# Where the causal mask enters the score banks: three mask products on TensorE, or one ScalarE write with the scores added to it

## What was changed

The mask becomes a float32 tile. ScalarE copies it into all three banks in one instruction (128x768), right after it has copied pT out of them; for the first row it does so before the first step ends, after three dummy products on TensorE have written the banks once. The three mask products of each row go; the score products accumulate onto what ScalarE wrote, and wait for it (`mask_set`) where they waited for the pT copy. Each head's transpose is told which of the two in a bank is the first. The warming products at the start go to another bank.

```diff
--- before.py
+++ after.py
@@ -125,7 +125,7 @@
         coef_b = sb("coef_b", [T, D])
         ident = sb("ident", [128, 128])
         ident_b = sb("ident_b", [128, 128], bf16)
-        causal = sb("causal", [128, 2 * T], bf16)
+        causal = sb("causal", [128, 2 * T])
         warm_sb = sb("warm_sb", [128, WARM], bf16)
         half_neg = sb("half_neg", [T, 1])
         eps_sb = sb("eps_sb", [T, 1])
@@ -229,6 +229,8 @@
         qk_done = sem("qk_done")
         qkT_ps = sem("qkT_ps")
         qkT_done = sem("qkT_done")
+        s_opened = sem("s_opened")
+        mask_set = sem("mask_set")
         s_ps = sem("s_ps")
         max_done = sem("max_done")
         p_done = sem("p_done")
@@ -462,6 +464,10 @@
                     dst, first, w = coef_b[:, :], 0, D
                 act.copy(dst, ps_c[n % 2][:, first:first + w]).then_inc(coef_done, 1)
 
+            def set_mask():
+
+                act.copy(s_all, causal[:, :].unsqueeze(1).to_broadcast([T, HPB, 2 * T])).then_inc(mask_set, 1)
+
             def exponentials(b, slots):
 
                 for h in slots:
@@ -530,6 +536,9 @@
                     if b >= 1:
                         act.wait_ge(pv_ps, b)
                     act.copy(pT[:, :].rearrange("p (j n) -> p j n", j=HPB), s_all).then_inc(pT_done, 1)
+                    if b + 1 < B:
+                        act.wait_ge(pT_done, b + 1)
+                        set_mask()
                 for m in HID_ACT["inverse"].get(t, ()):
                     gelu(0, m)
                 if is_row(t, NORM2):
@@ -543,6 +552,10 @@
 
             def between(t):
 
+                if t == TOKENS:
+                    act.wait_ge(consts_done, 3)
+                    act.wait_ge(s_opened, 1)
+                    set_mask()
                 if t in PREFILL:
                     prefill(PREFILL[t])
                 for n in SPLIT_STEPS.get(t, ()):
@@ -789,7 +802,7 @@
 
 
                 for _ in range(n):
-                    pe.matmul(s_bank[2][:, 0:WARM], warm_sb[:, 0:128], warm_sb[:, :], start=True, stop=True)
+                    pe.matmul(ps_x[:, 0:WARM], warm_sb[:, 0:128], warm_sb[:, :], start=True, stop=True)
 
             pe.wait_ge(warm_set, 1)
             keep_busy(WARM_START)
@@ -833,6 +846,9 @@
 
             pe.wait_ge(consts_done, 3)
             pe.wait_ge(wqkv_done, 4)
+            for j in range(HPB):
+                mm = pe.matmul(s_bank[j][:, 0:2 * T], warm_sb[:, 0:128], warm_sb[:, 0:2 * T], start=True, stop=True)
+            mm.then_inc(s_opened, 1)
 
             pe.matmul(ps_v[:, 2 * T:3 * T], ident_b[:, :], ident_b[:, :], start=True, stop=True)
 
@@ -873,15 +889,13 @@
 
                     b = t - SCORE
                     pe.wait_ge(qkT_done, b + 1)
-                    if b >= 1:
-                        pe.wait_ge(pT_done, b)
-                    for j in range(HPB):
-                        pe.matmul(s_bank[j][:, 0:2 * T], ident_b[:, :], causal[:, :], start=True, stop=False)
+                    pe.wait_ge(mask_set, b + 1)
                     for c in range(2):
                         for j in range(HPB):
                             part = slice(j * HD, (j + 1) * HD)
                             mm = pe.matmul(s_bank[j][:, c * T:(c + 1) * T], qkT[part, c * T:(c + 1) * T],
-                                           qkT[part, (2 + c) * T:(3 + c) * T], start=False, stop=(c == 1))
+                                           qkT[part, (2 + c) * T:(3 + c) * T], start=False, stop=True,
+                                           skip_group_check=True)
                     mm.then_inc(s_ps, 1)
                 if is_row(t, VALUES):
 
@@ -956,8 +970,9 @@
                     for h in range(HEADS):
                         if h in (0, 4):
                             pe.wait_ge(p_done, 2 * b + 1 + h // 4)
-                        mm = pe.transpose(s_bank[h // 2][:, (h % 2) * T:(h % 2 + 1) * T],
-                                          p[:, h * T:(h + 1) * T], ident[:, :])
+                        mm = pe.matmul(s_bank[h // 2][:, (h % 2) * T:(h % 2 + 1) * T], p[:, h * T:(h + 1) * T],
+                                       ident[:, :], start=(h % 2 == 0), stop=True, is_transpose=True,
+                                       skip_group_check=True)
                     mm.then_inc(pT_ps, 1)
 
             def result(g, m, rows=range(GROUP)):
```

## What the kernel has to compute

```python
# x: (16, 128) token ids; D = 192, 6 heads of 32, hidden 768; float32
h = layernorm(tok_table[x] + seg_table[seg] + pos_table) * gamma + beta
q, k, v = (split_heads(layernorm(h) @ A @ W) for A, W in ((qA, qB), (kA, kB), (vA, vB)))
q, k = q * cos + rot(q) * sin, k * cos + rot(k) * sin
att = einsum('bhqd,bhkd->bhqk', q, k) / sqrt(32)
att = softmax(where(tril(ones((128, 128))), att, -inf))
h = h + merge_heads(einsum('bhqk,bhkd->bhqd', att, v)) @ o_w
h = h + new_gelu(layernorm(h) @ W0.T + b0) @ W1.T + b1     # W0, W1: weights times a table of coefficients
```

## The kernel as it stood

| | us |
|---|---|
| median of 3 runs | 210.48 (210.35 to 213.78) |
| the profiled execution | 210.03, its span 208.2 |
| TensorE busy | 188.5 (91%) |
| VectorE busy | 142.2 (68%) |
| ScalarE busy | 116.4 (56%) |
| GpSimd busy | 104.4 (50%) |
| chain that ended last, by engine | PE 44%, ACT 16%, POOL 15%, DVE 13%, issue 10% |

### One profiled run, no edit

One profiled execution on the slowest core, in us unless ns is written; L12 is line 12 of the kernel. 1 busy time (PEld: TensorE's weight loads), 2 busy tenths in 40 slices (PEclk: granted clock), 3 DMA queues, 4 the chain that ended last, 5 costly groups with the idle time before them and its releaser, 6 DMA issues.

```text
span 208.2 us, 4009 instructions
## 1 busy us (share of the span) xinstructions
PE 188.5 (91%) x1301; PEld 135.3 (65%) x1301; DVE 142.2 (68%) x384; ACT 116.4 (56%) x366; POOL 104.4 (50%) x187
## 2 busy tenths in 40 slices
PE   7988967999899999999999898869889999999874
PEld 5745634566566656665666566548568998989774
DVE  3777061578877977797778676854488688587762
ACT  2556255368766966786687579875862322232100
POOL 7668162557777787768743947764232104003300
PEclk9999597699999999999999999999999999999999
DMA  5275101011011101110100000000000002020021
GB/s 159 77 205 134 15 2 19 0 20 24 1 21 19 19 6 19 19 20 2 19 3 0 5 3 0 0 0 3 0 0 3 2 2 76 0 79 0 0 94 57
DMA packets 6502, 5.86 MB, mean 28 GB/s; under 512 B 841, under 2 KB 6105, under 8 KB 6482
## 3 DMA queue, kind: packets, MB, share of 16 engines
q1 hardware_dynamic: 4194, 3.65, 5.9%
q0 software_dynamic: 1920, 1.57, 5.1%
q10 hardware_dynamic: 368, 0.39, 0.7%
HBM read 4.03 MB, written 1.57 MB: 27 GB/s over the span
## 4 chain that ended last, share of the span: by engine, by line
PE 44%; ACT 16%; POOL 15%; DVE 13%; issue 10%; POOLq 0%; DVEq 0%; ACTq 0%
POOL rstd L342 8%; PE ps_qkv L843 7%; PE ps_s L970 6%; PE ps_x L843 4%; PE ps_s L792 4%; ACT x L541 4%; PE ps_qkv L861 3%; POOL ve L340 3%; PE ps_s L972 3%; ACT p L468 3%; DVE oT L646 2%; ACT v_sb L487 2%; PE ps_pv L970 2%; POOL nbias L402 2%; ACT x2T L497 2%
## 5 line engine op out<-in xcount | busy, mean ns | idle before, releaser
L468 ACT ACTIVATE p<-ps_s,nmax 128x128 f32<-128x128 f32 x96 | 33.9, 380 | 0.0
L342 POOL TENSOR_TENSOR rstd<-ve,half_neg 128x1 f32<-128x1 f32 x48 | 28.4, 592 | 3.9 <-POOL ve L340 0.2
L610 DVE SCALAR_TENSOR_TENSOR cos_part<-ps_qkv,rstd,rope_sb 128x384 f32<-128x384 f32 x16 | 9.9, 617 | 25.9 <-PE ps_qkv L865 25.9
L417 POOL TENSOR_TENSOR H<-H,b 128x768 f32<-128x768 f32 x4 | 8.0, 2010 | 37.0 <-PE ps_pv L972 37.0
L329 POOL DMA_INDIRECT H<-in_tok_table,ids_seg_sb x16 | 24.2, 1512 | 4.4 <-issue 2.8
L367 POOL TENSOR_TENSOR qk<-cos_part,sin_part 128x384 f32<-128x384 f32 x16 | 16.0, 999 | 20.3 <-DVE sin_part L612 20.3
L970 PE MATMUL ps_s<-w_parts,hT_hi 128*128 128x384 f32 x72 | 21.9, 357 | 2.2 <-DVE hT_lo L741 1.3
L861 PE MATMUL ps_qkv<-wqkv,x1T 128*128 128x288 f32 x64 | 20.6, 448 | 2.2 <-ACT coef_b L463 1.4
L541 ACT ACTIVATE x<-H,nbias,rstd 128x192 f32<-128x192 f32 x16 | 8.8, 547 | 23.8 <-POOL nbias L402 23.8
L741 DVE TENSOR_TENSOR hT_lo<-h_act,hT_hi 128x512 fp32r<-128x512 f32 x24 | 21.2, 882 | 0.8
L468 ACT ACTIVATION_READ_ACCUMULATOR p<-ps_s,nmax 128x1 f32 x96 | 21.0, 219 | 0.0
(11 more groups left out here) (134 smaller groups left out, 446.4 us busy)
## 6 DMA issues: line engine op xcount, KB each, us to landing
out<-H SPq DMA_DIRECT2D x3, 384.0 KB, 2.6
w<-in_w_proj SPq DMA_DIRECT2D x1, 576.0 KB
rows_sb<-in_rows_in SPq DMA_DIRECT2D x2, 192.0 KB, 4.2
w<-in_w_fc SPq DMA_DIRECT2D x1, 384.0 KB
w<-in_w_fc SPq DMA_DIRECT2D x2, 192.0 KB
out<-H SPq DMA_DIRECT2D x4, 96.0 KB, 1.6
H<-in_tok_table,ids_seg_sb POOLq DMA_INDIRECT x16, 3.6
proj_sb<-in_qkv_low_rank ACTq DMA_DIRECT2D x2, 108.0 KB, 3.3
```

Source lines behind the costliest of these rows:

```text
L342: pool.tensor_tensor(rstd[k][b % 2][:, :], ve[k][:, :], half_neg[:, :], ALU.pow)\
L468: e = act.activation(p[:, h * T:(h + 1) * T], s_bank[h // 2][:, (h % 2) * T:(h % 2 + 1) * T], ACT.Exp, bias=nmax[:, h:h + 1], accum_out=rs ...
```

## Timing with the edit

Change in run time: +1.2%.

The changed kernel took 212.95 us (median of 4 runs, 212.86 to 213.11), the kernel before 210.82 us over 4 runs: a ratio of 1.012, 95% interval 1.0086 to 1.0155. At that ratio it is slower by 2.5 us of 210.5. Some launches of a kernel run slower at a lower granted clock: the medians include them and the ratios leave them out, so a ratio need not be the quotient of two medians. The profiled execution took 213.11 us with a span of 211.3 us, against 210.03 and 208.2, so the two traces differ by 3.1 us. The mean granted TensorE clock was 0.943 in all four runs; in the profiled run before it was 0.966.

A forecast was written before the change was run, and what follows sets the result against it. The middle was taken as bound by GpSimd's small statistics, ScalarE's normalisation and VectorE's ordered work, so unchanged; the ends summed +0.85 - 0.75 + 0.4 + 0.15 = about +0.6 us, giving 211.1 us, range 209.6 to 213.0.

The forecast's parts named there:

- The middle steps: Steps of about 7.1 us: mask products off the chain, the 0.80 us write fits ScalarE's idle time; no change.
- The write in step 1: ScalarE's mask write ahead of the prefill and last coefficient copies, for which TensorE waits: adds about 0.85 us.
- The dummy products at the start: Three dummy products on TensorE at the kernel's start: add 0.1 to 0.2 us.
- The products saved in step 2: At low clock the mask products delay scores and the maxima wait for TensorE; removing them gives back 0.75 us.
- Step 16: TensorE waits 0.85 to 0.9 us longer for the mask and saves 0.42 us of products: +0.4 us.
- the strongest way to a slower end: Long mask write or low clock costs 0.3 us or more in each of 15 steps: about 215.5 us; slower, 8%.

## Looking back

### Why the prediction was right about the middle and wrong about the ends

The prediction was 211.1 us in a range of 209.6 to 213.0 us. The time, 212.95 us, lies just inside, but the change forecast was +0.6 us and the measured one +2.5 us (ratio 1.012, 1.0086 to 1.0155).

**The main cause.** The middle steps did not change. The change costs time at the two ends of the pipeline, where TensorE has no other work to put into a wait: it waits for ScalarE's mask write in step 1, and in step 16 it loses its full clock.

In step 1 the write of 0.80 us stands in front of a prefill and two coefficient copies that TensorE needs before it may go on. It moved the next projection from +0.68 to +1.53 us against the trace before. With that one write put behind those copies, the ratio to the kernel before fell from 1.012 to 1.0062, and five of seven runs at a clock of 0.941 to 0.943 took 211.78 to 211.97 us, where the changed kernel took 212.86 to 213.11 (the other two: 212.62 and 212.92). In a pair of kernels whose idle time was filled with products of zeros, the same move took TensorE's idle time ahead of that projection from 1.44 to 0.58 us.

In step 16 the scores wait 1.82 us instead of 0.98 and three products are gone, the clock then falls to half, and the step takes 1.6 us longer, of the 3.1 us between the two traces. With 14 products of zeros put into that wait, and the wait left as it was, seven of 12 runs took 211.14 to 211.30 us, and the ratio fell to 1.0052. The wait is not the only thing that can bring the fall: with the products taken out and no mask write at all the step lost 1.6 us too, and with the products kept and a ScalarE copy of the same shape (0.83 us) added it lost 1.5 us.

By the ratios each place is worth about half of the loss. They come from different sets of runs, and their intervals of about 0.35% to either side overlap at the edges with that of the changed kernel, so the halves are rough.

**The middle steps: right.** It was argued that the mask products are not on the path of the middle steps, and that the write fits into ScalarE's idle time there. The period is 7.10 us before and after, and also with the products taken out alone, the write took the 0.80 us that were expected, and the normalisation behind it still waited 0.80 us for GpSimd.

**The write in step 1: right as far as it went.** Predicted +0.85 us; it measured 1.53 - 0.68 = 0.85. The dummy products at the start were given 0.1 to 0.2 us and moved the first projection by 0.16 (13.48 instead of 13.32 us). What was left out is the rest of the 0.68 us that stand ahead of the write: 0.27 are there before the exponentials of step 1, and about 0.4 come from six transposes at the lower clock (1.54 us instead of 1.14), since the clock fell near 30.1 us where it had fallen near 33.5.

**The products saved in step 2: the step that failed.** It was said that 0.75 us come back there, because the trace before showed the maxima waiting for TensorE. The maxima did gain it (from +1.53 to +0.77 us), but it did not reach the next pT copy, which is 1.46 us late. TensorE's transposes right behind also wait for ScalarE's copy of the values, which follows the projections and was 1.53 us late; they came 1.03 us late. The later and longer low clock, which lasted to about 43.8 us instead of 40.3, took the rest. The prediction took the clock of this stretch as given, where its start and end moved. With the products taken out alone, with no mask at all, the kernel took 211.6 us against 210.17, ratio 1.0053 (1.002 to 1.0085), not faster. Beside the write their removal is worth something: with that copy added and the products kept, the ratio was 1.0213 (1.0189 to 1.0236), and with write and removal together 1.012.

**Step 16: the mechanism failed, not only a size.** Predicted was +0.4 us, as 0.85 to 0.9 us of added wait less 0.42 us of products. The wait grew by 0.84 us, as said, but was not what cost: with products of zeros put into it, from one pT copy to the next this step took 8.00 us, as in the kernel before, with 14 of them, and 7.99 us with three. The exponentials behind it were held by other work and started with no further lag. What cost 1.6 us was the fall of the clock that followed, from 142.8 to 146.2 us. The prediction had named low clock as the strongest way to a slower end, but as a thing of every step; it came in the first steps and in step 16 only.

The clock explains a good part, not all. The kernel before itself took 209.78 to 210.09 us in the runs with a clock near 0.965 and 211.49 to 212.16 in those at 0.941 to 0.942. The changed kernel, at 0.943 in all four, took 212.86 to 213.11: about 1.1 us more than the kernel before at an equal clock; the rest of the 2.5 us goes with its having the lower one in all four runs. Per the Trainium skill, "TensorE: Matmul & The Clock Gate", section "What's actually happening", the clock gate has two states, half and full rate, set by recent activity, and its monitor does not start anew with the kernel, so the place of a change differs from run to run. The traces agree with the first: the granted clock is 0.5 or 1.0. For the second there are no two traces of one kernel, but the kernel before had mean clocks from 0.941 to 0.966, so its low stretches did differ from run to run.

What stays open: why the clock fell near 30 us. The mask write of that step starts only at 33.47 us, so the wait for it is not the reason. Three products of zeros in the place of the mask products in step 1 did not bring the clock back (it fell at 30.5 us, ratio 1.0122), so the missing products have not been shown to be the reason either. The cause is not known.

### What to carry to other kernels

Work that is free in a pipeline's steady steps must be checked again in the first and last ones, where the same engine has other work queued behind it and TensorE has no reserve: there, put the new instruction behind whatever TensorE waits for. A saving on an engine whose clock follows its activity need not be worth its busy time; look at the granted clock of the stretch, since the clock may take the saving back. When two kernels differ by about 1%, compare runs of an equal granted clock before naming a cause.

### What the runs showed of the hardware that was not expected

- Products of zeros that nothing reads, put into TensorE's idle time in the first steps, made the kernel before faster: 208.78 us against 210.62, with the clock at 0.974 to 0.99 instead of 0.941 to 0.965.
- The clock stayed at its lower level while TensorE was busy without a gap: the first product of step 2 in the kernel before, which began at 33.99 us, was followed by work without a gap up to 40 us, with a granted clock of 0.55 from 34 to 41 us. Busy time in the profile did not raise it at once.
- The clock fell in step 16 without a longer wait ahead of the scores (0.98 us, as in the kernel before), once the three mask products of each step (0.49 us in step 16) were taken out: the clock was 0.72 from 140 to 146 us, and the step lost 1.6 us.
- A low stretch removed in one place can turn up elsewhere: with three products of zeros put into step 16 and the clock kept up behind it, one execution had it at about 201 to 204.5 us instead, and its span was 211.3 us as before the edit.
